# A mixture of experts with router logits as jobs of their own, weight splits within the first expert tiles, and sequences divided three and five

**Profile.** How to read it: one execution, slowest core, us unless ns; L and a number is a source line. 1 busy time by engine, 2 the same in 40 slices (tenths; PEclk the granted TensorE clock), 3 DMA queues, 4 the chain that set the end, 5 groups by cost and what they waited for, 6 DMA issues and landing times. The chain is left out here.

```text
span 1263.1 us, 23536 instructions
## 1 busy us (share of the span) xinstructions
PE 976.9 (77%) x6698; PEld 838.3 (66%) x6698; DVE 914.6 (72%) x2691; ACT 699.5 (55%) x1813; POOL 637.6 (50%) x596
## 2 busy tenths in 40 slices
PE   3389999999999976673878988890694678775895
PEld 2279999999999965562767877780482344442674
DVE  4789999999999966877656677773464566754464
ACT  5357777777777645462656666561520354555453
POOL 5567777777777744386686666664200011111032
PEclk9779999999999996666999999895795666786897
DMA  6098000000000018123567776564263132301001
GB/s 225 1 267 226 1 0 0 0 0 0 0 0 0 0 25 331 44 103 119 119 129 116 111 137 116 101 95 88 92 228 108 53 91 55 97 7 76 5 25 43
DMA packets 83369, 102.00 MB, mean 81 GB/s; under 512 B 9925, under 2 KB 73176, under 8 KB 82904
## 3 DMA queue, kind: packets, MB, share of 16 engines
q1 hardware_dynamic: 66680, 80.00, 21.2%
q0 software_dynamic: 16608, 21.01, 10.4%
HBM read 51.47 MB, written 49.22 MB: 80 GB/s over the span
## 5 line engine op out<-in xcount | busy, mean ns | idle before, releaser
L1133 POOL DMA_INDIRECT sums<-y,token_ids x94 | 146.3, 1557 | 73.2 <-ACT y L1210 51.2
L739 POOL TENSOR_TENSOR probs<-probs,inv 128x256 f32<-128x256 f32 (+1 forms) x128 | 125.9, 1003 | 100.3 <-DVE inv L767 100.3
L1428 PE MATMUL up_ps<-up_high_w,xt 128*128 (+1 forms) x440 | 143.2, 368 | 17.5 <-issue 9.8
L818 DVE TENSOR_TENSOR qpart<-qb,trig 64x512 f32<-64x512 f32 x128 | 136.1, 1063 | 7.8 <-ACT qb L685 4.9
L291 POOL TENSOR_TENSOR r_rstd<-r_ve,minus_half 128x2 f32<-128x2 f32 x24 | 17.1, 714 | 239.3 <-DVE r_ve L279 239.3
L723 ACT ACTIVATE probs<-probs,neg 128x128 f32<-128x128 f32 (+1 forms) x256 | 113.9, 460 | 2.3 <-DVE neg L788 2.3
L1836 PE MATMUL ws_ps<-k_stack,q_stack 50*128 50x256 f32 x256 | 72.3, 410 | 54.0 <-DVE wtop L1928 25.1
L1428 PEld LDWEIGHTS up_ps<-up_high_w,xt 128*128 128x128 f32 x440 | 86.6, 204 | 34.5 <-issue 32.6
L1928 DVE TENSOR_REDUCE wtop<-ws_ps 128x2 f32<-128x512 f32 x128 | 82.7, 687 | 34.6 <-PE ws_ps L1836 34.4
L1909 ACT ACTIVATE wprobs<-wst_ps 128x1024 f32<-128x1024 f32 x64 | 65.4, 1024 | 73.1 <-PE wst_ps L1861 73.0
L1836 PEld LDWEIGHTS ws_ps<-k_stack,q_stack 50*128 50x128 f32 x256 | 50.1, 256 | 77.3 <-DVE wtop L1928 39.0
(11 more groups left out here) (246 smaller groups left out, 3475.9 us busy)
## 6 DMA issues: line engine op xcount, KB each, us to landing
sorted<-blank SPq DMA_DIRECT2D x2, 6227.5 KB, 28.6
shared_space<-sorted SPq DMA_DIRECT2D x94, 132.5 KB
qk_scratch<-wqk SPq DMA_DIRECT2D x16, 512.0 KB, 3.3
q_stack<-qk_scratch SPq DMA_DIRECT2D x96, 64.0 KB
k_stack<-qk_scratch SPq DMA_DIRECT2D x96, 64.0 KB
up_raw<-in_up SPq DMA_DIRECT2D x8, 704.0 KB, 10.3
sums<-blank SPq DMA_DIRECT2D x2, 1152.0 KB, 29.5
codes<-in_codes SPq DMA_DIRECT2D x1, 2304.0 KB, 8.8
```

The lines of the kernel that those rows point to most:

```text
L739: ins = pool.tensor_tensor(probs[:, j % 4, :, cols], probs[:, j % 4, :, cols], inv[:, j % 4, t:4:2].rearrange("p (u o) -> p u o", o=1).to_ ...
L818: ins = dve.tensor_tensor(qpart[a:a + 64, :].rearrange("p (u t) -> p u t", u=2), qb[z:z + 64, r, :].rearrange("p (u t) -> p u t", u=2), w[ ...
L1133: pool.indirect_dma_start(m.io["sums"][q][j % 2], bass.IndirectOffsetOnAxis(ids[:, tile_number(i) % 8:tile_number(i) % 8 + 1], 0), y[:, i ...
L1428: mm = pe.matmul(out, xt[:, r, part, kt * P:(kt + 1) * P], weights(of, kt), start=kt == 0 and (part, of) == (0, 0), stop=last and kt == KT ...
```

**Starting point.**

| | us |
|---|---|
| median of 3 runs | 1265.51 |
| lowest, highest | 1263.15, 1275.71 |
| profiled execution, own time | 1264.4 |
| profiled execution, span | 1263.1 |
| PE busy | 976.9 (77%) |
| DVE busy | 914.6 (72%) |
| ACT busy | 699.5 (55%) |
| POOL busy | 637.6 (50%) |

**Task.**

```python
def _L0_ffn_ref(x, gate_w, gate_b, w1_shared, w2_shared, w3_shared, w1_routed, w2_routed, w3_routed):
    TOP_K = 4
    logits = jnp.einsum('ed,btd->bte', gate_w, x)
    scores = jax.nn.sigmoid(logits) + gate_b
    weights, indices = jax.lax.top_k(scores, TOP_K)
    weights = weights / weights.sum(-1, keepdims=True)
    shared_out = jax.nn.silu(x @ w1_shared) * (x @ w3_shared) @ w2_shared
    one_hot = jax.nn.one_hot(indices, n_experts, dtype=x.dtype)
    router_probs = (weights[..., None] * one_hot).sum(-2)
    h1 = jnp.einsum('btd,edc->btec', x, w1_routed)
    h2 = jnp.einsum('btd,edc->btec', x, w3_routed)
    h3 = jax.nn.silu(h1 * h2)
    experts_out = jnp.einsum('btec,ecd->bted', h3, w2_routed)
    routed_out = jnp.einsum('bted,bte->btd', experts_out, router_probs)
    return shared_out + routed_out
...
    x = x + _layernorm(_L0_attn_ref(_layernorm(x, axis=-1), ...), axis=-1)
    x = x + _layernorm(_L0_ffn_ref(_layernorm(x, axis=-1), ...), axis=-1)
```

**Patch.** The first part of the sequences becomes 3 and the second 5 (39 and 55 tiles, still 94). The logits leave the shared jobs and become 16 short jobs with a transpose and a gate product of their own, so that every block of 128 tokens is transposed twice. The positions are now: 6 logit jobs; the first routing; 4 shared jobs; five times two logit jobs and a shared job; the second routing (position 25); 7 shared jobs; four empty positions; the tiles from position 36. The weight units 1 to 8 are split at positions 33, 35, ... 47, that is two before the first tile and six during it and the eleven behind it, and the tiles of the first part wait for their own unit only (every expert is given at least one tile, by the first limit of the count table). The normalisation steps run at every position from 7 to 11. The scatters of the first part come by two at positions 7 to 11 and by fourteen at 12; those of the second by ten ahead of the tiles and one at each of the next thirty positions.

```diff
--- before.py
+++ after.py
@@ -22,7 +22,7 @@
 HEADS0, LAT = 16, 128
 NE, TOPK, HE = 16, 4, 176
 ROW = D + 1 + 2 * TOPK
-PARTS = ((0, 4), (4, 8))
+PARTS = ((0, 3), (3, 8))
 HEADS1, HD = 16, 16
 NGLOBAL = 62
 HID = 704
@@ -884,24 +884,42 @@
     BRANCH, X = 0, 1
     WID = NE + TOPK
     NP = max(z - a for a, z in PARTS) * 2
-    jobs = [("shared", t // 2, t) for t in range(NT)] + [None] * LY
+    middle = 2 * PARTS[0][1]
+    jobs = [("logit", t // 2, t) for t in range(middle)]
+    extra = [("logit", t // 2, t) for t in range(middle, NT)]
+    shared = [("shared", t // 2, t) for t in range(NT)]
+    EARLY = 4
+    jobs += shared[:EARLY]
+    del shared[:EARLY]
+    while extra:
+        jobs += extra[:2] + shared[:1]
+        del extra[:2], shared[:1]
+    second_route = len(jobs)
+    jobs += shared + [None] * LY
     first_tile = []
     for q, part in enumerate(PARTS):
         first_tile.append(len(jobs))
         jobs += [("tile", q, j) for j in range(most_tiles(part))]
-    index = {}
+    index, whole = {}, {}
     for pos, job in enumerate(jobs):
         if job:
             index[pos] = len(index)
-    TOTAL = len(index)
+            if job[0] != "logit":
+                whole[pos] = len(whole)
+    TOTAL = len(whole)
     POSITIONS = range(len(jobs) + LY)
 
     def at(pos, lag):
         pos -= lag
         return (index[pos], *jobs[pos]) if pos in index else None
 
-    def tile_number(i):
-        return i - NT
+    def work(pos, lag):
+
+        pos -= lag
+        return (whole[pos], *jobs[pos]) if pos in whole else None
+
+    def tile_number(g):
+        return g - NT
 
     def tile_index(q, j):
         return NT + sum(most_tiles(p) for p in PARTS[:q]) + j
@@ -1003,28 +1021,45 @@
             else:
                 eng.wait_ge(y_added[i % ADDS], 16 * ((i - NT) // ADDS + 1))
 
+        def rows_used(eng, i):
+
+            pos = [p for p in index if index[p] == i][0]
+            if jobs[pos][0] == "logit":
+                eng.wait_ge(log_done, jobs[pos][2] + 1)
+            else:
+                eng.wait_ge(up_done, whole[pos] + 1)
+
         def unit(u, width):
             a = NE if u == 0 else 2 * (u - 1)
             return slice(a * width, (a + (1 if u == 0 else 2)) * width)
 
         def unit_position(u):
-            return 2 * PARTS[0][1] + u
+            return first_tile[0] + (2 * u - 5 if u > 2 else 2 * u - 5)
 
         def routing_position(q):
-            return 2 * PARTS[q][1]
+            return (middle, second_route)[q]
+
+        def norm_steps(pos):
+
+            if pos < middle:
+                return [LJOB + pos // 2] if pos % 2 == 0 else []
+            k = LJOB + middle // 2 + pos - middle - 1
+            return [k] if LJOB + middle // 2 <= k < NSEQ + LNORM else []
 
         def scatters(pos):
 
-            turns = [p for p in range(routing_position(0) + 1, NT, 2)]
-            if pos in turns:
-                each = TOPK * 2 * (PARTS[0][1] - PARTS[0][0]) // len(turns)
-                k = turns.index(pos)
+            each, turns = 2, NSEQ + LNORM - LJOB - middle // 2
+            first = TOPK * 2 * (PARTS[0][1] - PARTS[0][0])
+            k = pos - middle - 1
+            if 0 <= k < turns:
                 return [(0, n) for n in range(k * each, (k + 1) * each)]
+            if k == turns:
+                return [(0, n) for n in range(turns * each, first)]
             every = TOPK * 2 * (PARTS[1][1] - PARTS[1][0])
             early = every // 4
-            if pos == NT + LY - 1:
+            if pos == first_tile[0] - 1:
                 return [(1, n) for n in range(early)]
-            n = early + pos - first_tile[0] - 1
+            n = early + pos - first_tile[0]
             return [(1, n)] if early <= n < every else []
 
         def parts_tail(pos):
@@ -1060,7 +1095,7 @@
                 sp.dma_start(m.io["sums"][q][0][row:row + P, :], y[:, i % ADDS, :]).then_inc(y_stored[i % ADDS], 16)
 
             def load_tile(i, kind, q, j):
-                n = tile_number(i)
+                n = tile_number(i - NT)
                 if j == 0:
                     sp.wait_ge(scattered[q], 16 * TOPK * 2 * (PARTS[q][1] - PARTS[q][0]))
                 if n >= RING:
@@ -1085,7 +1120,7 @@
                                  m.io["sums"][q][k][rows, :].rearrange("(u p) d -> p u d", p=P)).then_inc(sums_in[b % SUMS], 16)
 
             for pos in POSITIONS:
-                if job := at(pos, LY):
+                if job := work(pos, LY):
                     if job[1] == "shared":
                         store_shared(job[0], job[2], job[3])
                 for q, k in parts_tail(pos + 1):
@@ -1144,14 +1179,14 @@
             for k in range(LJOB):
                 norm_step(k)
             for pos in POSITIONS:
-                if pos % 2 == 0 and LJOB + pos // 2 < NSEQ + LNORM:
-                    norm_step(LJOB + pos // 2)
                 for q, n in scatters(pos):
                     scatter(q, n)
+                for k in norm_steps(pos):
+                    norm_step(k)
                 if pos == first_tile[0] + LY:
                     for i in range(NT - ADDS, NT):
                         row_out(pool, i)
-                if (job := at(pos, LY)) and job[1] == "tile":
+                if (job := work(pos, LY)) and job[1] == "tile":
                     add_rows(job[0], job[2], job[3])
                 for q, k in parts_tail(pos):
                     tail_step(q, k)
@@ -1190,14 +1225,15 @@
                 norm_step(k)
             unit_high(0)
             for pos in POSITIONS:
-                if pos % 2 == 0 and LJOB + pos // 2 < NSEQ + LJOB:
-                    norm_step(LJOB + pos // 2)
+                for k in norm_steps(pos):
+                    norm_step(k)
                 if job := at(pos, LT):
                     i, r = job[0], job[0] % 2
                     act.wait_ge(t_done, i + 1)
-                    wait(act, up_done, i - 1)
+                    if i >= 2:
+                        rows_used(act, i - 2)
                     act.copy(xt[:, r, 0, :], xt_ps[r][:, 0:D]).then_inc(x_high, 1)
-                if job := at(pos, LY):
+                if job := work(pos, LY):
                     i, r = job[0], job[0] % ADDS
                     act.wait_ge(down_done, i + 1)
                     if i >= ADDS:
@@ -1208,7 +1244,7 @@
                         n = tile_number(i)
                         act.wait_ge(weight_ready, n + 1)
                         act.activation(y[:, r, :], y_ps[:, 0:D], ACT.Copy, scale=weight[:, n % 8:n % 8 + 1]).then_inc(y_out, 1)
-                if job := at(pos, LU):
+                if job := work(pos, LU):
                     i, r = job[0], job[0] % 2
                     act.wait_ge(up_done, i + 1)
                     wait(act, hid_ready, i - 1)
@@ -1216,12 +1252,12 @@
                         act.activation(gated[:, r, :], up_ps[r][:, 0:HE], ACT.Silu).then_inc(lifted, 1)
                     else:
                         act.copy(gated[:, r, :], up_ps[r][:, HE:2 * HE]).then_inc(lifted, 1)
-                if job := at(pos, LH):
+                if job := work(pos, LH):
                     i, r = job[0], job[0] % 2
                     act.wait_ge(turned_h, i + 1)
                     wait(act, down_done, i - 1)
                     act.copy(ht[:, r, 0, :], ht_ps[r][:, 0:2 * P]).then_inc(h_high, 1)
-                if (job := at(pos, LU)) and job[1] == "tile":
+                if (job := work(pos, LU)) and job[1] == "tile":
                     i, r = job[0], job[0] % 2
                     act.wait_ge(product_ready, i + 1)
                     wait(act, turned_h, i - 1)
@@ -1370,25 +1406,26 @@
                 norm_step(k)
             unit_low(0)
             for pos in POSITIONS:
-                if pos % 2 == 0 and LJOB + pos // 2 < NSEQ + LSTAT:
-                    norm_step(LJOB + pos // 2)
+                for k in norm_steps(pos):
+                    if k < NSEQ + LSTAT:
+                        norm_step(k)
                 if job := at(pos, LT):
                     i, r = job[0], job[0] % 2
                     dve.wait_ge(x_high, i + 1)
                     dve.tensor_tensor(xt[:, r, 1, :], xt_ps[r][:, 0:D], xt[:, r, 0, :].bitcast(F32), ALU.subtract).then_inc(x_low, 1)
                     if job[1] == "tile":
-                        n, j = tile_number(i), job[3]
+                        n, j = tile_number(i - NT), job[3]
                         if n >= 8:
-                            row_out(dve, i - 8)
+                            row_out(dve, i - NT - 8)
                         row = xin[:, n % RING, :]
                         dve.tensor_copy(ids[:, n % 8:n % 8 + 1], row[:, D:D + 1]).then_inc(tag_ready, 1)
                         dve.scalar_tensor_tensor(out=pick[:, n % 2, :], in0=row[:, D + 1 + TOPK:ROW], scalar=count[:, SLOT + j:SLOT + j + 1],
                                                  in1=row[:, D + 1:D + 1 + TOPK], op0=ALU.is_equal, op1=ALU.mult).then_inc(picked, 1)
```

(46 more changed lines are left out.)

**Predicted.** Chains ahead of the first tile, then POOL's scatters and DVE's splits among the tiles, were taken to set the pace. Terms 11 + 4 + 5 + 3 = 23 us, 18 taken: 1283 us, range 1262 to 1298.

**Effect.** Run time went up by 0.89%.

The changed kernel took 1274.51 us (median of 4 runs, 1270.48 to 1280.91), the kernel before beside it 1264.33 us. The ratio is 1.0089, with a 95% interval of 1.0058 to 1.012: slower by a little under 1%. The profiled execution of the changed kernel took 1272.62 us, with a span of 1271.3 us.

The account below looks back on a forecast made before the run.

Parts of the forecast that it names:

- The most likely case: Whole kernel: slower by over 1%, chance 0.58, with 18 us taken as the likeliest loss, giving 1283 us.
- The stretch ahead of the first tile: From first logits to first expert tile: first tile predicted at 606 us instead of 595.13, 11 us later.
- Norm steps of two scatters: Behind the first routing: five norm steps with two scatters each follow it, about 6 us a step.
- a position of the short jobs: Between the routings, after the norm steps: fourteen positions, eight logit and six shared jobs, at 2 us each.
- its sentence on the other side: Without weight splits, positions run at full clock, about 1.3 us each; first tile 15 us earlier than now, 1256 us; faster by over 1%: 0.1.
- The shared jobs behind the second routing: Between second routing and first tile: six shared jobs, some 18 us with PE starting cold, then drain and load.
- The weight splits among the tiles: Six units over twelve tiles put DVE at 3.6 us a tile, 0.4 above POOL: 5 us.
- The scatters among the tiles: About 26 scatters instead of 20 among the tiles, POOL at 3.2 us a tile against 2.5 without one: 4 us.
- The last tail: Last residual tail: one more sequence, whose data DVE waits for, costs 3 us, somewhat less than its full round.
- The discount: Of the summed 23 us, 18 were taken for the likeliest case, since queued work overlaps partly.

**Why the forecast came out on the right side, and which steps of it missed.**

The forecast was slower by 18 us, 1283 us, in a range of 1262 to 1298. The kernel took 1274.5 us, 10 us more than before; the side was right and the size 1.7 times too large. The most likely case was put at slower by over 1%, and the 0.9% measured fell into "within 1%", which had 0.32. Single steps were off by up to 17 us, in both directions; that the sum came out as near as it did is in part luck.

- **Main cause.** In the profiled executions the mixture ends 12.7 us later (905.3 us against 892.6). Two things make it up. Dividing the sequences three and five costs 7 us: with four and four put back in the changed kernel the mixture ended at 898.3 us (1268.5 us in all), and three and five alone in the kernel before moved the end by 7.4 us. The other 5.7 us are the balance of the new order and the moved weight splits: with both, and four and four sequences, the first tile comes 6.7 us earlier, and from the first tile to the tenth add 11.8 us are lost (52.0 us instead of 40.2), which leaves 5.1; the last 0.6 come behind that.
- **How firm this is.** The losses among the tiles and in the tail repeat in all eight traces. From the tail's first sum to the next stage the four kernels with five sequences in the last part take 30.1 to 30.8 us, the four others 25.0 to 25.3. From the tenth to the 31st add it is 62.4 to 63.4 against 57.1 to 59.2, from there to the last add 162.5 to 163.5 against 165.7 to 167.1; in sum the division costs 6 to 7 us. From first tile to tenth add the four kernels with splits among the tiles take 51.9 to 55.5 us, the four others 38.8 to 40.2. Positions ahead of the tiles are less firm: the same instructions ahead of the first routing took 4.1 us longer in one execution, where the clock rose from 1.2 to 2.4 GHz at 508 us and not at 497. By the times alone the 7 us of the division are not clear of noise (with four and four put back 1.0068 of the kernel before, with an interval of 1.0031 to 1.0105, against 1.0089), but that the rest costs something is.
- **The stretch ahead of the first tile** was forecast 11 us longer and is 5.8 us shorter. This is the step that failed. The first routing was put some 20 us earlier and came 22.5 earlier, so that was right; what was too long is the work between the routings. The second routing was put at 566 us and came at 551. Norm steps of two scatters took 4.6 us each and not 6 (three of them from 507.9 to 521.8 us on POOL), and a position of the short jobs 1.5 us and not 2 (three positions are 4.4 us: 532.3 to 536.7 us in the timeline of PE). Those three positions ran at 2.4 GHz, and with the splits gone DVE had slack (busy 23.0 of 45.1 us between the routings, where the kernel before has 34.6 of 42.6); over the whole stretch the granted clock was 0.72, against 0.67. The forecast had put the full clock into its sentence on the other side, at 1.3 us a position, which is nearer to what happened.
- **The shared jobs behind the second routing** were the right mechanism and the right size. From the end of that routing to the first tile the changed kernel takes 23.1 us, against 8.7, so 14.4 of the 20 us by which the routing ends earlier are given back. The forecast's own numbers for this stretch, from 582 to 606 us, are 24 us. The load of the first tile (issued at 587.1 us) stands in SyncE's order behind the store of the last shared job (586.97), though the second routing had ended at 566.3. With the new order alone (four and four, splits ahead of the tiles) it took 23.2 us and the first tile came at 603.7 us, 8.5 us later than before.
- **The weight splits among the tiles** were put at 5 us, from DVE's own work of 3.6 us a tile, and measure 12.3 (52.5 us from first tile to tenth add, against 40.2; with the splits ahead of the second routing 38.8). The forecast added up one engine. In the changed kernel DVE's half of a unit waits 1.0 us for ACT's, ACT's next activation waits 2.2 us behind DVE's half, and two tiles take 7.7 to 8.3 us instead of the forecast's 7.1 (DVE's own work in the trace is still less, 3.3 for the unit and 1.7 for each tile, 6.7 us). The sum of one engine left out the first tiles, too: from first tile to first add it takes 17.8 us instead of 11.5. With ACT's half of each unit moved one position earlier DVE's wait for it was gone, but two tiles took 8.9 us, that stretch 55.5 and the kernel 1280.4 us: DVE waited 2.37 us for a copy of ACT instead.
- **The scatters among the tiles** were put at 4 us and measure 3 (62.4 us from the tenth to the 31st add, against 59.2). That the middle tail has one sequence less, which gives 2 us back, was not in the sum.
- **The last tail** was put at 3 us and measures 5.3 (30.3 us from the first sum to the next stage, against 25.0): a fifth sequence brings a whole round, with a wait of 2.04 us for its data.
- **The discount.** The terms added up to 23 us and 18 were taken. The mixture's own 12.7 us is the sum that the forecast should be held against; two errors (17 us too many ahead of the tiles, 7 too few among them) partly cancel, which is luck.
- **Behind the mixture** the same instructions took 366.0 us, against 370.5. In the six other runs this rest is 366 to 370 us with no relation to what was changed, so I don't count it as an effect; what sets it stays open.

Neither part pays alone. With only the new order (four and four, splits still ahead of the second routing) the mixture ended 7.1 us late, with only the splits moved 7.7 us late, of which 4.1 were there before the first routing, with both 5.7. In the old order taking the splits out brought the first tile 10.0 us nearer to the first routing, and 13 were lost among the first ten tiles (53.1 us, against 40.2). PE still waited 3.73 and 3.98 us there for norms that stand behind lots of eight scatters on POOL; that these hold the rest was argued, not isolated. In the new order taking them out brought the first tile 15.2 us earlier (603.7 to 588.5 us), a little more than the 12.5 lost among the tiles. Whether the two parts help each other stays open, since the times of the kernels simply add: 1.0055 of the kernel before with the order alone, 1.0016 with the splits alone, 1.0068 with both.

The Trainium skill, Trainium Architecture — The Big Picture, section "Inside one NeuronCore", says that each engine has its own instruction stream and that engines meet only through semaphores. The traces agree: in the run with ACT's half moved earlier, ACT did nothing for 2.50 us while DVE was at a weight split, and began the copy that DVE then waited 2.37 us for only when its turn came.

**What to carry to other kernels.**

Work moved off a stretch is to be priced where it lands, by the chain through all the engines that take part in it, not by the busy time of one: here 3.3 us of DVE work put into every second tile made a pair of tiles take 8.0 us, where the forecast's sum over DVE said 7.1. When a serial step (a routing) is pulled forward, look at what then stands behind it: 14 of 20 us went to the jobs that had been in front of it. Uneven parts pay only if the shorter one lets something start earlier; here the longer last part brought 5 to 6 us of tail in every trace. Before reading a few us out of two traces, look whether they already differ where the instructions are still the same: here they did, by 4.1 us.

**What the runs showed of the hardware.**

A PE that is busy without a gap does not always have the full clock: with the splits ahead of the second routing it was busy 5.00 of 5.00 us in four windows running, at a granted clock of 0.50, while in the changed kernel the clock was 1.00 from 535 to 545 us with PE busy 9.31 of 10. DVE was not the busier one where the clock was low (5.9 of 20 us, against 4.75 of 10). Busy time of PE alone, as the profile models it, did not tell the clock here.

The same instructions can meet either clock from one execution to the next. From 497 to 508 us the kernel before ran at 1.00 and went through 70 matmuls; with only the splits moved, behind that stretch, it ran at 0.50 and went through 42. Among 29 executions of the kernel before, the longer ones have on the whole the lower mean clock: 0.852 in one of 1271.5 us, 0.880 in one of 1255.7 us.
